# Class rows as full tiles outside the stacks, a new order of the products by query and by key, and rounded bias rows

## The chip, the cores and the metric

The kernel runs on all eight cores of one Trainium2 chip. Each core gets the token ids with its own batch first and computes the output of that batch. The time is the device time of the slowest core in microseconds, as the median of several runs. Engines are named PE (TensorE), PEld (its weight loads), DVE (VectorE), ACT (ScalarE), POOL (GpSimd) and SP (SyncE).

## The reference, cut to what matters

```python
h = take(embeddings, x) @ project_kernel                     # (8, 256, 256)
h = h + attn(layernorm(h))                                   # linear attention with relu, 32 heads of 8
n = layernorm(h)
qkv = (n @ W_qkv).reshape(B, N, 3, 16, 16); q, k, v = ...
sim = (unit(g) * unit(q[:, 5:])).sum(-1).mean(-1)            # over all heads, tokens from the sixth on
sim = (sim - sim.min()) / (sim.max() - sim.min())            # extrema over all eight batches
pos = sim > 0.9                                              # a class for each token
logits = einsum(q * scale, k)
# attention among tokens of the same class; every key may also be one of the 5 first tokens,
# and the 5 first queries take the mean of the attentions over both classes
h = h + (softmax of the masked logits @ v) @ W_proj + b_proj
```

The minimum and the maximum run over all eight batches. So each core computes the similarities of all eight batches, and the attention of its own batch alone.

## The kernel before

A loop over the eight batches computes the linear attention of each and its similarities. Query and key of the own batch (16 heads of 16 channels) are split into three bf16 parts; SP copies them with 24 transfers into the stacks `q_st` and `k_st`, 96 partitions high, in which one product over the partitions gives the logits of a head. Two more rows of the stacks (`ROW_CLASS`) hold the classes: their product adds a large negative number where query and key have different classes. Two further rows (`ROW_MAX`) of `q_st` take minus the maximum of each query, split in two bf16 terms, so that the second product of a head (by key) comes out less its maximum and the exponential needs no bias.

After the loop come these steps, each engine in the order written:

- PE ends the last batch. The bias row of the guided query, `gq_bias`, is added by a product with a row of ones. Then the mixed values are turned and multiplied, and the values `v` are made.
- The class chain. DVE takes the extrema of `sim_all` per partition. PE turns them, DVE reduces them (`exta`) and puts them on a 2x2 diagonal (`ext_diag`), PE spreads them over all partitions, DVE computes the threshold `thr` and the classes `pos`, and PE turns these into rows. DVE and ACT write them as class rows of head 0, two transfers copy them to the other heads. Between its steps PE multiplies ones (`keep_warm`; each float32 product shows as two records).
- `logits_of_parts` and `classes_added` give the logits of heads 0 to 3 by query, the former over the 96 rows, the latter over the two class rows. DVE takes the maximum over the keys of each head (`largest`). `first_logits` does the same for the 5 first queries of all heads, from `q_reg`, which POOL copies from the stack when all 24 transfers have landed; DVE takes the maximum, ACT the exponential, PE turns it and DVE copies it.
- From head 4 on `logits_by_query` makes one product of 98 rows. Three PSUM banks serve it in turn, so it waits for the maximum of three heads before. When a group of four heads has its maxima, they are split (by POOL, the last group by DVE), turned by PE (`send_max`), negated by ACT (`minus_max`), and an SP transfer puts them in the stack. Group 0 takes no transfer: its products by key get a second product with `pick` and `first_mrow`.
- `logits_by_key`, the exponential on ACT (`exps`), the products with the values (`weighted_values`), turning back (`to_tokens`), the normalisation on DVE and the output product. The lines of PE from `logits_by_query(4)` on give the order in which all these are mixed.

## Time and profile before

| | |
|---|---|
| median of three runs | 119.42 us (118.71, 119.42, 120.22) |
| the profiled execution | 118.89 us, span of the slowest core (core 5) 117.1 us |
| spans of the cores | 115.8 to 117.1 us |
| granted clock | 1.0 on six cores, 0.985 on cores 2 and 6 |
| busy on core 5 | PE 93%, DVE 68%, ACT 50%, POOL 34% |

The page's busy shares are means over the whole program. The change is in the last 38 us, from the end of the last batch on, and there the engines take turns. So the rows further down are from the time lines of single engines, in which a group of instructions stands with its start, its length, its count and, in brackets, the idle time before it and what ended it. A matmul's length holds its way through the array: what a row of equal products costs per piece is the distance between their starts, or the piece of the chain of waits divided by its count.

### The profile page before, as it was taken

How to read it: one execution, taken by the hardware profiler on the slowest of the kernel's cores; microseconds unless marked ns; L12 is line 12 of the kernel's file. 1: busy time of each engine (PE TensorE's matmuls, PEld its weight loads, DVE VectorE, ACT ScalarE, POOL GpSimd, SP SyncE). 2: the span in 40 equal slices, each digit the busy share in tenths (PEclk: the TensorE clock that was granted, in tenths of full speed). 3: DMA queues.
4: the chain of work that ended last, by engine and by line, in shares of the span. 5: the costliest groups of instructions: out<-in, count | busy, mean ns of one | idle time of the engine just before them, and what ended most of it. 6: DMA issues, size and time to landing. Idle time of an engine off the chain costs nothing.

```text
span 117.1 us, 2618 instructions; the slowest of 8 cores (115.8 to 117.1 us)
## 1 busy us (share of the span) xinstructions
PE 108.4 (93%) x989; PEld 87.4 (75%) x989; DVE 79.1 (68%) x265; ACT 59.0 (50%) x122; POOL 40.3 (34%) x62
## 2 busy tenths in 40 slices
PE   5959999999999999999999999899999999798881
PEld 5854788879998899999988999796976685352340
DVE  2253842973639999889399897988646699752242
ACT  1312245475717787467388664722541154749420
POOL 2688781068840895834074700000200111000000
PEclk9999999999999999999999999999999999999999
DMA  3797151098260010000016666663000000000002
GB/s 50 56 287 212 25 148 36 14 221 125 77 114 0 3 48 6 22 22 6 0 33 68 62 60 68 85 111 65 0 0 5 11 0 1 0 3 0 6 0 90
DMA packets 6956, 6.26 MB, mean 54 GB/s; under 512 B 813, under 2 KB 6176, under 8 KB 6944
## 3 DMA queue, kind: packets, MB, share of 16 engines
q1 hardware_dynamic: 5854, 4.64, 23.2%
q0 software_dynamic: 512, 1.05, 3.6%
q10 hardware_dynamic: 578, 0.41, 1.2%
q8 instruction: 8, 0.13, 0.5%
q14 instruction: 4, 0.03, 0.1%
HBM read 4.20 MB, written 0.26 MB: 38 GB/s over the span
## 4 chain that ended last, share of the span: by engine, by line
PE 77%; DVE 7%; DMA 6%; ACT 5%; issue 3%; SPq 0%; DVEq 0%
PE ps L1093 10%; PE ps L1159 8%; PE ps L1085 7%; PE ps L1126 7%; DMA aqkv<-in_attn_qkv_t 6%; PE ps L1100 5%; PE ps L1388 4%; PE ps L1057 4%; PE ps L1323 3%; PE ps L1134 2%; PE ps L1194 2%; ACT ex L616 2%; PE ps L1115 2%; PE ps L1217 2%; PE ps L1249 2%
## 5 line engine op out<-in xcount | busy, mean ns | idle before, releaser
L329 POOL DMA_INDIRECT emb<-in_embeddings,ids x16 | 15.7, 979 | 5.2 <-issue 2.7
L376 POOL TENSOR_TENSOR gq_part<-gq_part,gq_bias 128x544 f32<-128x544 f32 x6 | 8.2, 1364 | 17.4 <-ACT gq_part L491 17.4
L1057 PE MATMUL ps<-ones 128*128 128x128 f32 x66 | 11.6, 314 | 1.3 <-DVE kv L654 1.3
L498 ACT ACTIVATE kv<-ps,rs 128x512 f32<-128x512 f32 x16 | 10.7, 686 | 3.8 <-PE ps L1093 3.4
L616 ACT ACTIVATE ex<-ps 128x512 f32<-128x512 f32 x16 | 8.8, 602 | 5.7 <-PE ps L1372 4.1
L1057 PEld LDWEIGHTS ps<-ones 128*128 128x128 f32 x66 | 9.9, 220 | 2.1 <-DVE kv L654 1.3
L981 DVE TENSOR_REDUCE mx<-ps 128x2 f32<-128x512 f32 x16 | 9.9, 684 | 2.2 <-PE ps L1323 1.4
L1126 PE MATMUL ps<-vk,q_t 128*128 128x144 f32 x64 | 9.1, 286 | 0.0
L1126 PEld LDWEIGHTS ps<-vk,q_t 128*128 128x128 f32 x64 | 8.4, 190 | 0.0
L1093 PE MATMUL ps<-qkv_emb_hi,emb_t_hi 128*128 128x512 f32 x16 | 7.1, 442 | 0.2 <-DVE emb_t_lo L703 0.2
L792 DVE TENSOR_SCALAR den<-ps,eps_sd 128x32 f32<-128x32 f32 x16 | 3.3, 247 | 5.8 <-PE ps L1126 5.1
L508 ACT ACTIVATE mix_t_hi<-ps 128x512 fp32r<-128x512 f32 x7 | 4.2, 597 | 5.2 <-PE ps L1134 3.9
L477 ACT ACTIVATE gq_sq<-gq 128x512 f32<-128x512 f32 x7 | 4.4, 630 | 4.7 <-DVE gq L734 4.7
L1093 PE MATMUL ps<-qkv_emb_hi,emb_t_lo 128*128 128x512 f32 x16 | 6.3, 394 | 0.0
L1093 PE MATMUL ps<-qkv_emb_lo,emb_t_hi 128*128 128x512 f32 x16 | 6.3, 391 | 0.0
L423 POOL COPY q_reg<-q_st 96x20 bf16<-96x20 bf16 x4 | 0.6, 198 | 15.3 <-DMA k_st<-qk_parts 15.3
L1159 PE MATMUL ps<-gq_mix_hi,mix_t_hi 128*128 128x272 f32 x28 | 5.1, 303 | 0.6 <-ACT mix_t_hi L508 0.4
L429 POOL CAST mxs<-mx 128x8 bf16<-128x8 f32 x3 | 0.6, 189 | 14.6 <-DVE mx L981 14.6
L1388 PE MATMUL ps<-ex,v_st 128*32 128x261 f32 x64 | 5.0, 394 | 0.6 <-ACT ex L616 0.5
L804 DVE TENSOR_TENSOR mix<-ps,rden 128x256 f32<-128x256 f32 x14 | 5.3, 419 | 0.2
L1085 PE MATMUL ps<-gq_gram_hi,emb_t_hi 128*128 128x400 f32 (+1 forms) x16 | 5.3, 332 | 0.1
L504 ACT ACTIVATE q_t<-ps 128x512 f32<-128x512 f32 x8 | 4.8, 595 | 1.2 <-PE ps L1100 1.1
(252 smaller groups left out, 295.4 us busy)
## 6 DMA issues: line engine op xcount, KB each, us to landing
fqkv<-in_ffn_qkv SPq DMA_DIRECT2D x1, 768.0 KB
q_st<-qk_parts SPq DMA_DIRECT2D x12, 64.0 KB
k_st<-qk_parts SPq DMA_DIRECT2D x12, 64.0 KB
aqkv<-in_attn_qkv_t SPq DMA_DIRECT2D x1, 512.0 KB
aproj_b<-in_attn_proj_bias SPq DMA_DIRECT2D x1, 257.0 KB
fq<-in_ffn_qkv SPq DMA_DIRECT2D x1, 256.0 KB
aqkv<-in_attn_qkv_t ACTq DMA_DIRECT2D x1, 256.0 KB
emb<-in_embeddings,ids POOLq DMA_INDIRECT x16, 5.1
```

Of the source, the lines that this page charges most:

```text
L329: nc.gpsimd.indirect_dma_start(out=emb[:, n, :], out_offset=None, in_=embeddings, in_offset=bass.IndirectOffsetOnAxis(ap=ids[:, n:n + 1].b ...
L376: nc.gpsimd.tensor_tensor(gq_part[:, b % 3, :, :], gq_part[:, b % 3, :, :], gq_bias[:, :].unsqueeze(1).to_broadcast([P, T, GW]), ALU.add). ...
L498: nc.scalar.activation(kv[:, t, :, :, 0:QP].rearrange("p k j c -> p (k j) c"), ps[:, BK + t, :].rearrange("p (k c) -> p k c", c=QP), ACT.R ...
L616: nc.scalar.activation(ex[:, h // GH, h % GH, :, 0:S], ps[:, BL[h % 3], :].rearrange("p (t q) -> p t q", t=T), ACT.Exp).then_inc(ex_ready, 1)
L981: nc.vector.tensor_reduce(mx[:, g, j:T * GH:GH], ps[:, unit_bank(h), :].rearrange("p (t q) -> p t q", t=T), axis=AX.X, op=ALU.max).then_in ...
L1057: mm(ps[:, bank, 0:P], ones[:, :], ones[:, :], start=True, stop=True)
L1085: ins = mm(ps[:, BD + t, cols], emb_tile(b, t, e), gq_gram[w][:, cols], start=(e + w == 0), stop=(e == 1))
L1093: ins = mm(ps[:, BK + t, :], emb_tile(b, t, e), qkv_emb[w][:, C:3 * C], start=(e + w == 0), stop=(e == 1))
L1100: ins = mm(ps[:, BQ, m * S:(m + 1) * S], qkv_emb[w][:, m * P:(m + 1) * P], emb_t[e][:, b, :], start=(e + w == 0), stop=(e == 1))
L1126: ins = mm(ps[:, BN + t, k * (P + AH):(k + 1) * (P + AH)], q1_t[:, k, t * P:(t + 1) * P], vk[:, k, :], start=True, stop=True)
L1159: ins = mm(ps[:, BD + t, 0:GW], mix_t[e][:, k, t * P:(t + 1) * P], gq_mix[w][:, k, :], start=(b > 0 and e + w + k == 0), stop=(e == 1 and ...
L1388: ins = mm(ps[QP * j:QP * (j + 1), BPV[g], 0:NQ], v_st[:, t, GH * g + j, :], ex[:, g, j, t, :], start=(t == 0), stop=(t == T - 1))
```

## The change

- The classes no longer lie in the stack's first head. `q_cls` and `k_cls` are tiles of 128 partitions, zero outside the two class rows, and the separate class products (`classes_added`, `first_classes_added`) multiply these full tiles. Both transfers now fill the class rows of all 16 heads from them, and `class_in` is awaited ahead of the first product by key and not ahead of `logits_by_query(4)`.
- Heads 4 to 7 get their logits by query as heads 0 to 3 do: parts, then classes.
- `first_logits` is split. Its sixteen products of parts, with the waits for the 24 transfers (`stack_in`) and for POOL's copies (`qx_ready`), stand now right behind the value product, ahead of the extrema's transpose. The products of parts of head 0 and of heads 1 to 3 stand between the steps of the class chain, where ones were multiplied. The class products of heads 0 to 3 follow each other.
- Of 18 products of ones in this part 7 are left.
- `send_max`, `weighted_values`, `to_tokens` and `minus_max` have other places in the order of PE and ACT. Group 0 keeps its second product, groups 1 to 3 their transfer.
- The bias row is rounded into two float32r rows (ACT makes the first and a rounded row of ones in batch 5, DVE the remainder), and four products replace the two float32 ones.
- POOL fills three tiles more and has 14 fills and not 13.

```diff
--- before.py
+++ after.py
@@ -115,6 +116,8 @@
...
+        bias_row = pair("bias_row", [1, GW])
+        ones_row = sb("ones_row", [1, P], F32R)
@@ -166,11 +169,15 @@
...
-        q_reg = sb("q_reg", [ROW_MAX, FH, WIN], BF16)
...
+        q_cls = sb("q_cls", [P, S], BF16)
+        k_cls = sb("k_cls", [P, S], BF16)
+        reg_cls = sb("reg_cls", [P, WIN], BF16)
+        q_reg = sb("q_reg", [ROW_CLASS, FH, WIN], BF16)
...
-        first_mrow = sb("first_mrow", [P, S], BF16)
+        sub_mrow = sb("sub_mrow", [P, 1, S], BF16)
@@ -300,13 +307,13 @@
...
-            sp.dma_start(q_st[ROW_CLASS:ROW_MAX, 1:FH, 0:S],
-                         q_st[ROW_CLASS:ROW_MAX, 0:1, 0:S].to_broadcast([2, FH - 1, S])).then_inc(class_in, 16)
...
-            for g in range(1, NG):
+            sp.dma_start(q_st[ROW_CLASS:ROW_MAX, :, :],
+                         q_cls[ROW_CLASS:ROW_MAX, :].unsqueeze(1).to_broadcast([2, FH, S])).then_inc(class_in, 16)
...
+            for g in SENT:
...
-                             mrow[:, g, :]).then_inc(mrow_in[g - 1], 16)
+                             mrow[:, g, :]).then_inc(mrow_in[g], 16)
@@ -341,17 +348,18 @@
...
-            for i, (dst, value) in enumerate(((q_st[ROW_CLASS:ROW_MAX, 0, 0:REG], 0.0),
-                                              (q_st[ROW_CLASS:ROW_CLASS + 1, 0, 0:REG], 1.0),
+            for i, (dst, value) in enumerate(((q_cls[:, :].bitcast(F32), 0.0),
+                                              (k_cls[:, :].bitcast(F32), 0.0),
+                                              (reg_cls[:, :].bitcast(F32), 0.0),
+                                              (q_cls[ROW_CLASS:ROW_CLASS + 1, 0:REG], 1.0),
+                                              (reg_cls[ROW_CLASS:ROW_MAX, :], -1.0),
+                                              (reg_cls[ROW_CLASS:ROW_CLASS + 1, :], 0.0),
...
-                                              (k_st[ROW_CLASS:ROW_MAX, 0, 0:REG], 0.0),
...
-                                              (q_reg[ROW_CLASS:ROW_MAX, 0, :], -1.0),
-                                              (q_reg[ROW_CLASS:ROW_CLASS + 1, 0, :], 0.0),
@@ -539,6 +547,8 @@
...
+                    nc.scalar.activation(bias_row[0][:, :], gq_bias[0:1, :], ACT.Copy).then_inc(bias_hi, 1)
+                    nc.scalar.activation(ones_row[:, :], ones[0:1, :], ACT.Copy).then_inc(bias_hi, 1)
@@ -599,16 +609,16 @@
...
-            nc.scalar.activation(q_st[ROW_CLASS:ROW_MAX, 0, REG:S], ps[ROW_CLASS:ROW_MAX, 4, REG:S], ACT.Identity,
+            nc.scalar.activation(q_cls[ROW_CLASS:ROW_MAX, REG:S], ps[ROW_CLASS:ROW_MAX, 3, REG:S], ACT.Identity,
...
-            act.dma_start(k_st[ROW_CLASS:ROW_MAX, 1:FH, 0:S],
-                          k_st[ROW_CLASS:ROW_MAX, 0:1, 0:S].to_broadcast([2, FH - 1, S])).then_inc(class_in, 16)
+            act.dma_start(k_st[ROW_CLASS:ROW_MAX, :, :],
+                          k_cls[ROW_CLASS:ROW_MAX, :].unsqueeze(1).to_broadcast([2, FH, S])).then_inc(class_in, 16)
...
-                nc.scalar.activation(mrow[:, g, :] if g else first_mrow[0:2 * GH, :], ps[0:2 * GH, BM, 0:S], ACT.Copy,
+                nc.scalar.activation(sub_mrow[0:2 * GH, TAKEN.index(g), :] if g in TAKEN else mrow[:, g, :], ps[0:2 * GH, BM, 0:S], ACT.Copy,
@@ -629,16 +639,15 @@
...
-            for h in range(4):
+            for h in range(3):
...
-            for h in range(4, 6):
-                exps(h)
+            exps(3)
...
-            for h in range(6, 8):
+            for h in range(4, 7):
...
-            for h in range(8, FH):
+            for h in range(7, FH):
@@ -908,6 +917,9 @@
...
+            dve.wait_ge(bias_hi, 2)
+            nc.vector.tensor_tensor(bias_row[1][:, :], gq_bias[0:1, :], bias_row[0][:, :].bitcast(F32),
+                                    ALU.subtract).then_inc(bias_lo, 1)
@@ -971,7 +983,7 @@
...
-            nc.vector.tensor_scalar(k_st[ROW_CLASS:ROW_MAX, 0, REG:S], ps[ROW_CLASS:ROW_MAX, 5, REG:S], BIG,
+            nc.vector.tensor_scalar(k_cls[ROW_CLASS:ROW_MAX, REG:S], ps[ROW_CLASS:ROW_MAX, 4, REG:S], BIG,
@@ -1050,7 +1062,7 @@
...
-            WARM_VALUES, WARM_SUM, WARM_CLASS, WARM_MAX, WARM_STACK = 4, 3, 3, 1, 3
+            WARM_VALUES, WARM_CLASS, WARM_MAX = 2, 2, 1
@@ -1281,8 +1293,10 @@
...
+            pe.wait_ge(bias_lo, 1)
...
-                mm(ps[:, BD + t, 0:GW], ones[0:1, :], gq_bias[0:1, :], start=False, stop=False)
+                for part in bias_row:
+                    mm(ps[:, BD + t, 0:GW], ones_row[:, :], part[:, :], start=False, stop=False)
@@ -1311,29 +1325,33 @@
                 for t in range(T):
-                    ins = mm(ps[:, unit_bank(h), t * S:(t + 1) * S], q_st[ROW_CLASS:ROW_MAX, 0, t * P:(t + 1) * P],
-                             k_st[ROW_CLASS:ROW_MAX, 0, :], start=False, stop=(t == T - 1))
+                    ins = mm(ps[:, unit_bank(h), t * S:(t + 1) * S], q_cls[:, t * P:(t + 1) * P], k_cls[:, :],
+                             start=False, stop=(t == T - 1))
                 ins.then_inc(s1_mm, 1)
...
                 pe.wait_ge(max_ready, turn_of(h - GH if h < GH + 3 else h - 3))
-                if h == GH:
-                    pe.wait_ge(class_in, 32)
-                for t in range(T):
-                    ins = mm(ps[:, unit_bank(h), t * S:(t + 1) * S], q_st[0:ROW_MAX, h, t * P:(t + 1) * P],
-                             k_st[0:ROW_MAX, h, :], start=True, stop=True)
-                ins.then_inc(s1_mm, 1)
-            def first_logits():
+                if h < 2 * GH:
+                    logits_of_parts(h)
+                    classes_added(h)
+                else:
+                    for t in range(T):
+                        ins = mm(ps[:, unit_bank(h), t * S:(t + 1) * S], q_st[0:ROW_MAX, h, t * P:(t + 1) * P],
+                                 k_st[0:ROW_MAX, h, :], start=True, stop=True)
+                    ins.then_inc(s1_mm, 1)
+            def first_logits_of_parts():
                 for g in range(NG):
                     for j in range(GH):
-                        mm(ps[QP * j:QP * (j + 1), BR, 0:S], q_reg[0:ROW_CLASS, g * GH + j, :],
+                        mm(ps[QP * j:QP * (j + 1), BR, 0:S], q_reg[:, g * GH + j, :],
                            k_st[0:ROW_CLASS, g * GH + j, :], start=(g == 0), stop=False)
+            def first_classes_added():
                 for j in range(GH):
-                    ins = mm(ps[QP * j:QP * (j + 1), BR, 0:S], q_reg[ROW_CLASS:ROW_MAX, 0, :],
-                             k_st[ROW_CLASS:ROW_MAX, 0, :], start=False, stop=True)
+                    ins = mm(ps[QP * j:QP * (j + 1), BR, 0:S], reg_cls[:, :], k_cls[:, :], start=False, stop=True)
                 ins.then_inc(s1_mm, 1)
@@ -1353,20 +1371,21 @@
...
             def logits_by_key(h):
+                g, j = divmod(h, GH)
                 if h == 0:
-                    pe.wait_ge(mrow_ready, 1)
-                elif h % GH == 0:
-                    pe.wait_ge(mrow_in[h // GH - 1], 16)
+                    pe.wait_ge(class_in, 32)
+                if j == 0:
+                    pe.wait_ge(*((mrow_ready, g + 1) if g in TAKEN else (mrow_in[g], 16)))
                 if h == 2:
...
                 for t in range(T):
-                    if h < GH:
+                    if g in TAKEN:
                         mm(ps[:, BL[h % 3], t * S:(t + 1) * S], k_st[0:ROW_MAX, h, t * P:(t + 1) * P],
                            q_st[0:ROW_MAX, h, :], start=(t == 0), stop=False)
-                        ins = mm(ps[:, BL[h % 3], t * S:(t + 1) * S], pick[:, h, :], first_mrow[:, :],
+                        ins = mm(ps[:, BL[h % 3], t * S:(t + 1) * S], pick[:, j, :], sub_mrow[:, TAKEN.index(g), :],
                                  start=False, stop=(t == T - 1))
@@ -1425,42 +1444,40 @@
             ins.then_inc(v2_mm, 1)
+            pe.wait_ge(stack_in, 16 * NLOAD)
+            pe.wait_ge(qx_ready, NG)
+            first_logits_of_parts()
             keep_warm(WARM_VALUES, 1)
...
             mm(ps[:, 2, 0:2], ones[:, :], zpair[:, :], start=True, stop=False)
-            keep_warm(WARM_SUM, 1)
+            logits_of_parts(0)
             pe.wait_ge(exta_ready, 1)
             mm(ps[:, 2, 0:2], ones[0:2, :], ext_diag[:, :], start=False, stop=True).then_inc(extrema_mm, 1)
-            keep_warm(WARM_CLASS, 1)
+            for h in range(1, GH):
+                logits_of_parts(h)
             pe.wait_ge(const_dve, 7)
...
                 for t in range(T):
-                    ins = mm(ps[ROW_CLASS:ROW_MAX, 4 + i, t * P:(t + 1) * P], pos[:, t:t + 1].to_broadcast([P, 2]),
+                    ins = mm(ps[ROW_CLASS:ROW_MAX, 3 + i, t * P:(t + 1) * P], pos[:, t:t + 1].to_broadcast([P, 2]),
                              ident_bf[:, :], start=True, stop=True)
...
-            pe.wait_ge(stack_in, 16 * NLOAD)
-            for h in range(GH):
-                logits_of_parts(h)
+            keep_warm(WARM_CLASS, 2)
...
                 classes_added(h)
-                keep_warm(WARM_MAX if h else 0, BL[0])
-            pe.wait_ge(qx_ready, NG)
-            first_logits()
-            keep_warm(WARM_STACK, BL[0])
+            first_classes_added()
             logits_by_query(4)
-            send_max(0)
+            keep_warm(WARM_MAX, BL[0])
             logits_by_query(5)
...
             logits_by_query(6)
+            send_max(0)
             turn_first_exps()
@@ -1469,36 +1486,36 @@
             logits_by_query(9)
             logits_by_key(2)
             logits_by_query(10)
+            send_max(1)
             logits_by_key(3)
             logits_by_query(11)
-            send_max(1)
+            keep_warm(WARM_MAX, BPV[0])
             logits_by_query(12)
-            keep_warm(WARM_MAX, BPV[0])
             logits_by_query(13)
             weighted_values(0, 0)
             logits_by_query(14)
             weighted_values(0, 1)
+            send_max(2)
+            logits_by_query(15)
             logits_by_key(4)
             logits_by_key(5)
-            send_max(2)
-            logits_by_query(15)
             logits_by_key(6)
             logits_by_key(7)
             send_max(3)
             to_tokens(0, BT[0])
             weighted_values(1, 0)
-            weighted_values(1, 1)
             logits_by_key(8)
             logits_by_key(9)
             logits_by_key(10)
-            to_tokens(1, BT[1])
+            weighted_values(1, 1)
             logits_by_key(11)
             logits_by_key(12)
             logits_by_key(13)
+            to_tokens(1, BT[1])
+            logits_by_key(14)
             weighted_values(2, 0)
-            logits_by_key(14)
+            logits_by_key(15)
             weighted_values(2, 1)
-            logits_by_key(15)
             pe.wait_ge(mrow_ready, NG)
             pe.wait_ge(reg_ready, 4)
```

## Rows read from the trace of the kernel before

**Rows 1.** Spans of the cores: length, mean granted TensorE clock.
```profile
core 4: 116.4 us, clock 1.000
core 5: 117.1 us, clock 1.000
```

**Rows 2.** Chain of waits, core 5: start us, us, what with count.
```profile
78.09 0.86 PE ps L1145 x6
78.96 1.11 PE ps L1285 x4
...
96.72 0.11 PE ps L1367
...
99.87 0.61 PE ps L1372 x4
```

**Rows 3.** Time line of PE, core 5: start, us, line, out<-in, count [idle before].
```profile
83.94 1.05 PE L1057 MATMUL ps<-ones 128*128 128x128 f32 x8
85.22 0.27 PE L1431 MATMUL ps<-ident,ext 128*2 128x128 f32 x1 [0.23 <-DVE ext L953]
...
86.49 0.38 PE L1436 MATMUL ps<-ext_diag,ones 2*128 2x2 f32 x2
...
87.67 0.38 PE L1443 MATMUL ps<-ident_bf,pos 128*2 128x128 bf16 x4
...
88.96 0.60 PE L1314 MATMUL ps<-k_st,q_st 2*128 2x256 bf16 x4
...
91.39 0.62 PE L1332 MATMUL ps<-k_st,q_reg 96*32 96x256 bf16 x16
...
109.15 0.65 PE L1388 MATMUL ps<-ex,v_st 128*32 128x261 f32 x8 [0.47 <-ACT ex L616]
```

**Rows 4.** Time line of DVE, core 5.
```profile
85.84 0.22 DVE L964 TENSOR_SCALAR ext_diag<-ident,exta 2x2 f32<-2x2 f32 x1
...
87.17 0.30 DVE L970 TENSOR_SCALAR pos<-sim_all,ps,thr 128x2 bf16<-128x2 f32 x1
88.09 0.49 DVE L974 TENSOR_SCALAR k_st<-ps,k_class_bias 2x251 bf16<-2x251 f32 x1 [0.62 <-PE ps L1443]
89.39 2.49 DVE L981 TENSOR_REDUCE mx<-ps 128x2 f32<-128x512 f32 x4 [0.81 <-PE ps L1314]
92.28 0.42 DVE L988 TENSOR_REDUCE less_reg<-ps 128x1 f32<-128x256 f32 x1 [0.41 <-PE ps L1335]
93.35 1.89 DVE L981 TENSOR_REDUCE mx<-ps 128x2 f32<-128x512 f32 x3 [0.65 <-PE ps L1323]
...
95.45 4.87 DVE L981 TENSOR_REDUCE mx<-ps 128x2 f32<-128x512 f32 x8
101.05 0.69 DVE L981 TENSOR_REDUCE mx<-ps 128x2 f32<-128x512 f32 x1 [0.73 <-PE ps L1323]
```

**Rows 5.** Time line of ACT, core 5.
```profile
65.56 0.63 ACT L477 ACTIVATE gq_sq<-gq 128x512 f32<-128x512 f32 x1 [0.65 <-DVE gq L734]
...
95.21 2.59 ACT L616 ACTIVATE ex<-ps 128x512 f32<-128x512 f32 x4 [1.28 <-PE ps L1369]
97.69 0.36 ACT L611 ACTIVATE mrow<-ps 8x256 bf16<-8x256 f32 x1
...
104.47 3.73 ACT L616 ACTIVATE ex<-ps 128x512 f32<-128x512 f32 x7 [1.59 <-PE ps L1372]
```

**Rows 6.** Time line of POOL (GpSimd), core 5.
```profile
92.21 0.20 POOL L431 TENSOR_TENSOR mxs<-mx,mxs 128x8 bf16<-128x8 f32 x1
```

**Rows 7.** Time lines of PE and of POOL, core 4.
```profile
83.23 1.05 PE L1057 MATMUL ps<-ones 128*128 128x128 f32 x8
...
83.80 0.64 POOL L423 COPY q_reg<-q_st 96x20 bf16<-96x20 bf16 x4 [17.35 <-DMA k_st<-qk_parts]
```

**Rows 8.** Core 2: one stretch (busy us of each engine, granted clock), then DVE.
```profile
90.00:95.00 5.00, 5.00 (x43) 3.69 (x32) 2.84 (x8) 0.88 (x3) 0.39 (x2) 0.66 0.01 3
...
92.55 0.69 DVE L981 TENSOR_REDUCE mx<-ps 128x2 f32<-128x512 f32 x1 [1.58 <-PE ps L1323]
```

More of the change, by code:

```diff
@@ L75, in lm_tower @@
         BU, BL = (0, 1, 6, 7), (3, 4, 5)
+        SENT, TAKEN = (1, 2, 3), (0,)
         BM, BR = 2, 5
@@ L214, in lm_tower @@
             "eps_ready", "den_ready", "rden_ready", "mix_ready", "mixt_tr", "mix_hi", "mix_lo")
-        part_saved, part_biased = sems("part_saved", "part_biased")
+        part_saved, part_biased, bias_hi, bias_lo = sems("part_saved", "part_biased", "bias_hi", "bias_lo")
         gq_mm, gq_saved, sq_ready, nrm2_ready, nrm_ready, rnrm_ready, cos_ready, sim_ready = sems(
@@ L234, in lm_tower @@
         exr_ready, exr_tr, exr_put = sems("exr_ready", "exr_tr", "exr_put")
-        mrow_in = [sem(f"mrow_in{g}") for g in range(1, NG)]
+        mrow_in = {g: sem(f"mrow_in{g}") for g in SENT}
         s2_mm, ex_ready, pv_mm, pv_ready, tok_tr, rsum_ready, tok_ready, reg_ready = sems(
@@ L239, in lm_tower @@
             "resid_ready", "attt_tr", "att_saved", "pv_last", "out_mm", "last_ready", "out_stored")
-        NCONST = 15
+        NCONST = 16
         NLOAD = 2 * KC * sum(RUNS)
@@ L654, in _ @@
             nc.vector.memset(kv[:, :, :, :, QP:VW], 1.0).then_inc(const_dve, 1)
-            nc.vector.memset(first_mrow[:, :], 0.0).then_inc(const_dve, 1)
+            nc.vector.memset(sub_mrow[:, :, :], 0.0).then_inc(const_dve, 1)
             nc.vector.memset(pick[:, :, :], 0.0).then_inc(const_dve, 1)
```

## Prediction

> **What bounds the kernel now.** I read first the spans of the cores [rows 1]: core 5 ends last, at 117.1 us, and core 4 is the example of a core that comes a little earlier. The profiled execution took 118.89 us, so 1.8 us lie around the span; the median of the three runs shown is 119.42, 0.5 above it. Then the chain of waits, for what one product of a run on TensorE (PE) costs and for where the first key product behind a transferred row starts [rows 2]. Then the time lines of the part that the change rewrites, from 79 us on. Up to there it touches only GpSimd's constants and two small rows.
>
> On core 5 the last similarity product, the value product and eight warming records end at 84.99; the extrema are transposed at 85.22. A ping-pong of small steps follows between PE and VectorE (DVE): the 2x2 diagonal is ready at 86.06, but PE multiplies it only at 86.49, as the warming of `WARM_SUM` stands ahead; the classes are ready at 87.47 and turned at 87.67, again behind warming [rows 3, 4]. Class rows are put by 88.58 [rows 4], while PE still makes eight products of parts until about 89.0; the first class is added at 88.96 and DVE takes its first maximum at 89.39 [rows 3, 4]. From here to 101.74 DVE takes 16 maxima, the first rows' maximum and two copies. Its busy stretches are 2.49, 0.42, 1.89, 4.87 and 0.69, with the copies between the third and the fourth, and idle are 0.4 before the first rows' maximum, 0.65 before the fifth and 0.73 before the last [rows 4]: 1.8 us in which PE was late with a product. In the end the exponentials of ScalarE (ACT) wait for this: two groups of four, the first at 95.21 and the ninth at 104.47 [rows 5]; the last weighted values, which wait for ACT, start at 109.15 [rows 3].
>
> **Part 1, bias rows.** Two float32 products of one row (four records) take 1.11 us on the chain; four rounded ones of 272 columns replace them, at 0.14 each by the six of the same width before them (0.86): 0.57 [rows 2]. The transposes behind them need the mix from DVE as well, so not all of the 0.54 need come through. I take 0.4 (ends 0 and 0.54). The rows are made by two small ACT instructions, for which nothing of this width has a row; between 0.2 and 0.4 us each by the smallest and the eight-row ones. ACT is idle 0.65 just after their place [rows 5], and SyncE's queue is then still issuing the first parts' transfers, which stand ahead of the one that is delayed, so I cost them at nothing; if that cover were gone, 0.7 us. DVE's remainder (0.2 to 0.4) stands where DVE waits for PE anyway; PE's new wait for it comes some two products later and has nothing late to wait for. GpSimd's constants are one more fill ahead of its gathers: 0.3 us, with nobody waiting.
>
> **Part 2, the class chain.** The four waits each have an answer. The transpose of the extrema stays at 85.22: ahead of it stand now sixteen products for the first rows (0.55 us, 91.39 to 91.94 [rows 3]) and four warming records (0.43) in place of eight (0.85), 0.98 in all behind a start at 83.94, so 84.92 [rows 3]. The diagonal's product can start at about 86.10, as only one pair of bf16 products (0.22, at 0.11 each [rows 2]) is ahead: 0.39 earlier. The classes are then ready at 87.08; the six other products of parts end at about 87.1, so the turn comes at 87.12 and not 87.67: 0.55. Class rows are put at 88.03. Now nothing stands in between, since the parts are done: the first class is added at 88.07 and not 88.96. DVE's first maximum starts at 88.5 and not 89.39: **0.9 us**. Full-height class tiles cost what short ones do in columns: 0.11 a product [rows 2] against 0.6 for four with their tail [rows 3]; gain or loss 0.1 at most.
>
> **Part 3, DVE without gaps.** The four class additions follow without warming between them (8 x 0.11 = 0.9 us), the first rows' classes 0.22: PE is through at 89.2, and DVE finishes four maxima at 91.0 (88.5 + 2.49). So the first rows' maximum follows at once (to 91.41), and heads 4, 5 and 6, whose logits are now parts plus classes (four products, 0.44 and not 0.22), are on PE by 90.95. They no longer wait for the copied class rows; these are awaited ahead of the first product by key, 92.6, 4.6 us after the rows are put, where a row's transfer needs 1.8 (part 4). The fifth maximum starts at 91.41 and not 93.35, the seventh ends at 93.24, the copies at 93.55. PE then alternates product by query (0.22) and by key (0.44), 0.66 a step, DVE needs 0.61; three banks of lead bridge that, and the only blocking wait, sending group 1, needs maxima at 94.16 plus 0.53 for GpSimd's split [rows 4, 6]. The remaining nine maxima take 9 x 0.61 = 5.5: the last ends at **99.04 and not 101.74**, 2.7 us earlier. This is 0.9 plus the 1.8 of gaps.
>
> **Part 4, what of it reaches the end.** First exponential: product by key 92.6 + 0.44 + 0.17 = 93.2, against 95.21 [rows 5]. Row of group 1: sent at 94.7, ACT writes it after the third exponential, 95.10 to 95.46 (before 97.69), the transfer needs 1.8 (98.05 to the product at 99.87 [rows 2, 5]), so 97.3, hidden behind weighted values that run until 97.6. Group 2's row: 98.3 on ACT, landed 100.1. ACT does heads 4 to 6 from 98.4 to 99.98, row 3 until 100.34, head 7 until 100.90. PE waits for head 7 (a new stall of 0.5 us), then half of the weighted values (0.58), then key 8: its exponential starts at 101.95 and not 104.47, 2.5 earlier. Group 3's row has landed by 102.2, before it is wanted at 103.1. Eight exponentials at 0.53 (seven took 3.73 [rows 5]) end at 106.2, and the last weighted values start at 106.25 and not 109.15: 2.9 earlier, and behind them the order is unchanged. **Core 5: 0.4 + 2.9 = 3.3 us**, to 113.8.
>
> **Part 5, a wait that moves.** The stacks' 24 transfers and GpSimd's four copies were wanted at 91.4; the sixteen first products now stand ahead of the extrema. On core 5 the copies end at 83.09, before 83.54 (83.94 less 0.4). On core 4 they start only at 83.80 and end at 84.44, and its warming starts at 83.23 [rows 7], 82.83 after part 1. So PE waits 1.6 us there, of which 0.3 is slack against the extrema (85.22 less 84.92): 1.3 us lost, and the whole class chain behind it. Core 4: 116.4 - 3.3 + 1.3 = 114.4. Four of eight cores would wait, the others under 1 us. The slowest core is then core 4, and the gain 117.1 - 114.4 = **2.7 us**. With 1.8 around it 116.2, and 0.5 for the median: **116.7**.
>
> **Rule against trace.** On core 2 the mean granted clock from 90 to 95 us was 0.66, so 3.4 us at half (1.2 of 2.4 GHz), behind two-row class products, 32-column products and warming; the fifth maximum waited 1.58 us there and not 0.65, and PE's row has no idle in this stretch [rows 8]. The Trainium skill, page "TensorE: Matmul & The Clock Gate", part 1, says that the default state is throttled and that sustained activity releases it. By that rule the removal of warming speaks against this change, with 1.3 us as its price by rival (a); that a PE that the trace shows busy was throttled too is what the trace adds.
>
> **Rivals.** (a) *The clock falls in the class stage on the core that ends last.* For it: the change takes out some 22 warming records (2.4 us), and leaves gaps up to 0.6 us around the first sent maxima. Against it: wide products stand in for them and the two-row ones are gone. Price: between the 0.9 that the fifth maximum waited longer and the 1.7 that 3.4 us at half clock take from PE [rows 8], 1.3. Time 118.0, chance 0.2. (b) *The stacks land early on every core*, so part 5 costs nothing: 113.8 + 1.8 + 0.5 = 116.1, or 115.4 if part 1 and the first-row gaps give all. Chance 0.15. (c) *The gain stops at DVE*: the maxima end 2.7 earlier, but the exponentials wait for row transfers and for the late key products. ACT has 16 x 0.53 + 4 x 0.36 = 9.9 us of work from 93.2 and I give it 13.0, so 3.1 us of waits are already in; if one transfer more is exposed (1.8 us less its slack of 0.9 for group 3), the gain is 1.8: 117.6. Chance 0.12. (d) *Slower*: the PE clock falls and stays half through the alternation. A step is then 1.32 us against DVE's 0.61 and costs 0.7. Slower by 2% begins at 121.8, 5.1 above the forecast, so from eight of the twelve steps on (122.3); all twelve give 125.1. For it only the fall on core 2, which ended after 3.4 us; against it that the alternation is of wide products that follow each other closely. Chance 0.08. (e) *The edit does nothing*, because DVE's gaps come back elsewhere: 119, chance 0.03.
>
> **How the numbers follow.** My forecast keeps 0.42. A change of about 2% (2.4 us) is what a measurement of this kernel can tell from none, so the line lies at 117.0, close to my 116.7. Faster: nearly all of (b), 0.35 of the forecast's 0.42, a little of (a) and (c), 0.57. Slower 0.08. Same 0.35. Range: from 115.4, case (b) with the high ends, to 118.8, case (a) with 0.7 for part 1 uncovered; (d) and (e) stay out.
>
> **What would show it.** Right: on most cores the first maximum begins 1.3 us earlier, DVE has no idle over 0.2 between it and the last; the products for the first rows wait for GpSimd's copies on a core whose transfers land late; the ninth exponential starts near 101.5. Wrong: the extrema's transpose waits on most cores; a half clock between 87 and 100 on the last core; an ACT idle over 1 us that ends on a row's transfer; or a DVE idle of 0.5 in the alternation, which would mean that PE's step and not DVE's bounds.

## The result

The kernel after takes **115.18 us** (median of four runs, 114.84 to 115.67), the kernel before in the same comparison 119.42. One of the four runs of the kernel before was in a slow state (121.32 us) and is left out of that median, and all times, ratios and counts from here on are of fast runs alone. The ratio is 0.9646 with a 95% interval of 0.9558 to 0.9734. On the second chip, beside the experiments, it was 0.9724 (0.9611 to 0.9838). The forecast was 116.7 and faster. The direction holds; the time is 1.5 us below the forecast and 0.2 us below the low end of the range.

The profiled execution took 115.26 us. Spans and granted clock of some cores:

```profile
core 2: 112.6 us, clock 0.995
...
core 4: 112.7 us, clock 0.996
...
core 6: 112.2 us, clock 0.997
core 7: 113.4 us, clock 1.000
```

Core 7 ended last. Of PE's time line on core 7 these are the steps of [rows 3], then of its chain of waits those of [rows 2]:

```profile
83.16 0.62 PE L1349 MATMUL ps<-k_st,q_reg 96*32 96x256 bf16 x16
...
84.37 0.27 PE L1453 MATMUL ps<-ident,ext 128*2 128x128 f32 x1
...
85.26 0.38 PE L1458 MATMUL ps<-ext_diag,ones 2*128 2x2 f32 x2
...
86.38 0.38 PE L1466 MATMUL ps<-ident_bf,pos 128*2 128x128 bf16 x4
...
87.34 1.05 PE L1328 MATMUL ps<-k_cls,q_cls 128*128 128x256 bf16 x8
...
88.55 0.39 PE L1321 MATMUL ps<-k_st,q_st 96*128 96x256 bf16 x2
...
90.85 0.28 PE L1369 MATMUL ps<-ident_bf,mxs 128*8 128x128 bf16 x2 [0.36 <-POOL mxs L439]
...
100.15 0.65 PE L1407 MATMUL ps<-ex,v_st 128*32 128x261 f32 x8 [0.51 <-ACT ex L626]
...
105.52 0.65 PE L1407 MATMUL ps<-ex,v_st 128*32 128x261 f32 x8
```

```profile
77.64 0.88 PE ps L1157 x6
78.53 0.69 PE ps L1299 x4
...
87.40 0.35 PE ps L1328 x2
```

The bias products take 0.69 us on the chain and not 1.11. For the rest take the start of what follows the value product as the zero, 83.94 on core 5 before and 83.16 here, and compare distances from it. The diagonal's product follows 2.10 us after the zero (before 2.55), the classes' turn 3.22 (3.73), and the first class is added 4.18 after it, where it was 5.02. Head 4 is on PE at 88.55, the first sent maxima come at 90.85 behind 0.36 us of idle. The one new stall stands at 100.15: the weighted values of group 1 wait 0.51 us for the eighth exponential.

DVE on core 7, against [rows 4]:

```profile
84.99 0.22 DVE L976 TENSOR_SCALAR ext_diag<-ident,exta 2x2 f32<-2x2 f32 x1
...
85.94 0.29 DVE L982 TENSOR_SCALAR pos<-sim_all,ps,thr 128x2 bf16<-128x2 f32 x1
86.80 0.49 DVE L986 TENSOR_SCALAR k_cls<-ps,k_class_bias 2x251 bf16<-2x251 f32 x1 [0.57 <-PE ps L1466]
87.78 2.48 DVE L993 TENSOR_REDUCE mx<-ps 128x2 f32<-128x512 f32 x4 [0.49 <-PE ps L1328]
90.18 0.41 DVE L1000 TENSOR_REDUCE less_reg<-ps 128x1 f32<-128x256 f32 x1
90.51 1.88 DVE L993 TENSOR_REDUCE mx<-ps 128x2 f32<-128x512 f32 x3
92.30 0.38 DVE L1006 COPY ex<-ps 128x80 f32<-128x80 f32 x2
92.60 5.69 DVE L993 TENSOR_REDUCE mx<-ps 128x2 f32<-128x512 f32 x9
```

From the first maximum at 87.78 to the last at 98.29 are 10.51 us, before 12.35. No idle is left in brackets behind the first row. The forecast, on the scale of core 5, had the last maximum end at 99.04. The two zeros are 0.78 apart (83.94 less 83.16), and 98.29 + 0.78 is 99.07.

ACT, against [rows 5]:

```profile
92.51 1.93 ACT L626 ACTIVATE ex<-ps 128x512 f32<-128x512 f32 x3 [0.98 <-PE ps L1388]
...
99.53 0.57 ACT L626 ACTIVATE ex<-ps 128x512 f32<-128x512 f32 x1
101.16 4.12 ACT L626 ACTIVATE ex<-ps 128x512 f32<-128x512 f32 x8 [1.06 <-PE ps L1391]
```

The ninth exponential begins at 101.16, on the old scale 101.94 (forecast 101.95, before 104.47), and the weighted values of the last group at 105.52, on the old scale 106.30 (forecast 106.25, before 109.15). ACT is idle 1.06 us ahead of the ninth. This idle ends on a product of PE (`PE ps L1391`) and not on the landing of a row; the run "keys first" below takes it up.

Of part 5, the wait of the first products for GpSimd's copies, this is the only larger case in this execution, on core 0. Below it stand the copies on core 4:

```profile
83.19 0.62 PE L1349 MATMUL ps<-k_st,q_reg 96*32 96x256 bf16 x16 [0.81 <-POOL q_reg L431]
```

```profile
79.81 0.62 POOL L431 COPY q_reg<-q_st 96x20 bf16<-96x20 bf16 x4 [13.48 <-DMA k_st<-qk_parts]
```

On core 4 the copies had started at 83.80 in the kernel before [rows 7]. Here they start at 79.81 and are through long before they are wanted at 82.33, and the core spans 112.7 us where the forecast had 114.4. Of the other cores only core 2 waits, 0.21 us.

### The profile page after: what moved, and what is told of

It is laid out like the page before. It is cut to its first block, busy times and chain, and to the rows that moved or that the text cites. A ratio compares the mean times of both kernels' runs of the same rounds, so it can differ in the third digit from the quotient of the medians.

```text
span 113.4 us, 2595 instructions; the slowest of 8 cores (112.2 to 113.4 us)
## 1 busy us (share of the span) xinstructions
PE 105.8 (93%) x975; PEld 85.9 (76%) x975; DVE 79.3 (70%) x266; ACT 59.7 (53%) x124; POOL 40.6 (36%) x63
## 4 chain that ended last, share of the span: by engine, by line
PE 75%; DVE 9%; DMA 6%; issue 3%; ACT 3%; SPq 1%; POOL 0%; DVEq 0%
PE ps L1105 10%; PE ps L1171 9%; PE ps L1097 7%; PE ps L1138 7%; DMA fq<-in_ffn_qkv 6%; PE ps L1112 5%; PE ps L1407 4%; PE ps L1146 3%; PE ps L1206 3%; PE ps L1391 2%; DVE mx L993 2%; PE ps L1127 2%; ACT ex L626 2%; PE ps L1340 2%; PE ps L1261 2%
## 5 line engine op out<-in xcount | busy, mean ns | idle before, releaser
L1069 PE MATMUL ps<-ones 128*128 128x128 f32 x44 | 8.5, 336 | 1.3 <-DVE kv L663 1.3
L1069 PEld LDWEIGHTS ps<-ones 128*128 128x128 f32 x44 | 7.3, 242 | 1.7 <-DVE kv L663 1.3
L1112 PE MATMUL ps<-emb_t_hi,qkv_emb_hi 128*128 128x256 f32 x16 | 5.3, 332 | 0.0
```

The lines of the kernel that those rows point to most:

```text
L1069: mm(ps[:, bank, 0:P], ones[:, :], ones[:, :], start=True, stop=True)
L1112: ins = mm(ps[:, BQ, m * S:(m + 1) * S], qkv_emb[w][:, m * P:(m + 1) * P], emb_t[e][:, b, :], start=(e + w == 0), stop=(e == 1))
```

## The experiments

The "median core" is the median span over all cores and executions of a kernel; "under 0.99" counts the cores with a mean granted clock below that. Interval and ratio are against the kernel before on the same chip; the row "before" is the median of its 38 executions on all chips. "On the chain" means on the chain of waits that ends last.

| kernel | time us | ratio (95%) | median core us | under 0.99 |
|---|---|---|---|---|
| before | 118.98 | 1 | 115.95 | 50 of 304 |
| after, second chip | 115.44 | 0.9724 (0.9611 to 0.9838) | 112.9 | 0 of 32 |
| before, bias rows | 119.18 | 1.0016 (0.995 to 1.0082) | 115.7 | 11 of 48 |
| before, no warming | 119.84 | 1.0087 (1.0042 to 1.0132) | 117.0 | 72 of 72 |
| before, class tiles | 117.57 | 0.9896 (0.9833 to 0.9959) | 115.2 | 0 of 32 |
| before, four transfers more | 119.0 | 1.0019 (0.9972 to 1.0066) | 115.9 | 11 of 64 |
| after, four transfers more | 116.3 | none | 113.6 | 0 of 16 |
| after, first products late | 114.91 | 0.9659 (0.9585 to 0.9732) | 112.8 | 0 of 32 |
| after, keys first | 114.33 | 0.9615 (0.9529 to 0.9701) | 112.1 | 0 of 32 |
| after, old order | 116.17 | 0.9754 (0.9677 to 0.983) | 113.75 | 0 of 32 |
| after, 98 rows | 117.64 | 0.9851 (0.9784 to 0.9917) | 114.8 | 21 of 32 |
| after, short class products | 119.84 | 1.0052 (1.0011 to 1.0093) | 116.55 | 60 of 64 |
| after, no warming | 116.52 | 0.977 (0.9702 to 0.9837) | 112.75 | 9 of 32 |

**The kernel after again**, for the comparisons on that chip.

> The kernel after as it is, for comparison on this chip: 115.2 us, -3.5%; clock at full on all cores up to 110 us; on some cores the first products wait up to 0.8 us for the stacks.

115.44 us, clock as expected. The first products waited 0.92 us on core 0 and 1.03 on core 4, a little longer than expected, and not at all on the other six.

**Short class products in the kernel after.**

```diff
-    q_cls[:, t * P:(t + 1) * P], k_cls[:, :],
+    q_cls[ROW_CLASS:ROW_MAX, t * P:(t + 1) * P], k_cls[ROW_CLASS:ROW_MAX, :],
```

and the same for `reg_cls`.

> The kernel after with the class products over the two class rows alone (of the same tiles) and not over 128 rows. My theory: products cost by columns, 0.11 to 0.135 each, and time is within 0.3 us; the granted clock may fall on some cores in 87 to 92 as on cores 2 and 6 of the kernel before. Rival (height keeps the clock): half clock for 3.4 us on two or more cores, and +1 us if one of them ends last.

The whole gain is gone: 4.4 us more than the kernel after, and 60 of 64 cores had a lower clock. The rival is right, and by far more than it said. PE and then DVE on core 6, which ended last, and two stretches of that core (busy us of PE, PEld, DVE, ACT, POOL, then the granted clock):

```profile
87.10 1.04 PE L1328 MATMUL ps<-k_cls,q_cls 2*128 2x256 bf16 x8
...
88.29 0.39 PE L1321 MATMUL ps<-k_st,q_st 96*128 96x256 bf16 x2
88.61 0.39 PE L1328 MATMUL ps<-k_cls,q_cls 2*128 2x256 bf16 x2
88.93 0.62 PE L1069 MATMUL ps<-ones 128*128 128x128 f32 x2
...
87.52 2.49 DVE L993 TENSOR_REDUCE mx<-ps 128x2 f32<-128x512 f32 x4 [0.48 <-PE ps L1328]
...
94.12 0.69 DVE L993 TENSOR_REDUCE mx<-ps 128x2 f32<-128x512 f32 x1 [0.57 <-PE ps L1328]
```

```profile
90.00:95.00 5.00, 5.00 (x21) 2.36 (x22) 3.31 (x8) 0.84 (x2) 0.51 (x3) 0.50 0.01 1
95.00:100.00 5.00, 5.00 (x28) 3.28 (x26) 2.41 (x4) 2.76 (x5) 0.27 (x2) 0.56 0.01 3
```

And the same steps of PE in the kernel after, on core 7:

```profile
88.78 0.38 PE L1328 MATMUL ps<-k_cls,q_cls 128*128 128x256 bf16 x2
89.00 0.39 PE L1069 MATMUL ps<-ones 128*128 128x128 f32 x2
89.22 0.38 PE L1321 MATMUL ps<-k_st,q_st 96*128 96x256 bf16 x2
```

Two things are to be seen. While the clock is still full, a pair of tall products follows its tall neighbour at 0.22 us (88.78 to 89.00), a pair next to a short one at 0.32 (88.29 to 88.61 to 88.93). So a change between 2 rows and 96 or 128 costs 0.1 us, and PE's row shows it as busy; a change between 96 and 128 rows costs nothing (89.00 to 89.22). Then the clock is at half for all of the stretch from 90 to 95 and nearly all from 95 to 100, though from 94.02 on the products are tall again. A step of one product by query and one by key takes 1.28 us and DVE idles 0.57 to 0.70 before each of the next maxima (`0.57` in its row), where it idled nowhere.

Idle of PE is not what differs. On core 6 here PE was busy for 1.95 of the 2.5 us from 82.5 to 85; on core 0 of the kernel after it was busy for 1.73 of them, and that core kept a mean clock of 1.000. What the height changes in PE so that the clock falls, the pauses at each change or the rows in use, is not shown.

**The class tiles alone, in the kernel before.** Separate class products over 128 rows, order and warming as before. The cut shows the product alone; the class tiles, their fills and the two copies from them come with it, as in the kernel after.

```diff
-    q_st[ROW_CLASS:ROW_MAX, 0, t * P:(t + 1) * P], k_st[ROW_CLASS:ROW_MAX, 0, :],
+    q_cls[:, t * P:(t + 1) * P], k_cls[:, :],
```

> The kernel before with the class tiles alone: rows of classes in tiles of 128 partitions, separate class products over the full height, copies to 16 heads; order of PE, warming, waits and bias as before. From the run with short tiles in the kernel after (half clock on all but one core) the theory is that the height of these products holds the clock and the order takes DVE's gaps: the half clock of cores 2 and 6 is gone, DVE's gaps of 0.4, 0.65 and 0.7 us stay, time -1.0 to 0 us. Rival: the tiles are the gain, -3 us or more. Rival: the clock falls on some cores all the same, time as before.

A little better than the better end of my theory: 117.57, 1.0% less by the ratio, and no core of 32 under 0.99. Two neighbouring warming pairs of the class stage in the kernel before, with one class pair between them, then the same here, then DVE here, all on core 5:

```profile
89.50 0.49 PE L1057 MATMUL ps<-ones 128*128 128x128 f32 x2
...
90.23 0.49 PE L1057 MATMUL ps<-ones 128*128 128x128 f32 x2
```

```profile
88.74 0.39 PE L1061 MATMUL ps<-ones 128*128 128x128 f32 x2
...
89.18 0.39 PE L1061 MATMUL ps<-ones 128*128 128x128 f32 x2
```

```profile
88.72 2.49 DVE L985 TENSOR_REDUCE mx<-ps 128x2 f32<-128x512 f32 x4 [0.71 <-PE ps L1318]
...
92.00 1.89 DVE L985 TENSOR_REDUCE mx<-ps 128x2 f32<-128x512 f32 x3 [0.46 <-PE ps L1327]
...
99.69 0.69 DVE L985 TENSOR_REDUCE mx<-ps 128x2 f32<-128x512 f32 x1 [0.73 <-PE ps L1327]
```

The gap before the first rows' maximum is gone, since each of the three steps of class pair and warming pair is 0.44 us (88.74 to 89.18) and no longer 0.73 (89.50 to 90.23). The gap before the fifth maximum is 0.46 (0.65 before), the last 0.73 as it was. So the height gives 0.75 us on the median core. The time of the slowest falls by more, 1.2 us by the ratio and 1.4 by the medians: it lies 2.4 us above the median core and no longer 3.0. The tiles alone are a third of the whole gain.

**No warming in the kernel before**: `WARM_VALUES` to `WARM_STACK` set to 0.

> The kernel before without the 18 products of ones behind the value product, all else as it was. My theory: warming stood on the chain twice (diagonal 0.4 us, turn of the classes 0.2 us) and made DVE's gaps of 0.4 and 0.65 us, so first maximum 0.5 us earlier (parts still stand ahead of the class) and last maximum 1.2 to 2 us earlier, time -1.2 to -1.8 us, if the clock holds. Rival 1, the clock needs it: half clock for 3.4 us or more between 85 and 95 on most cores, time 0 to +2 us. Rival 2, the moved products of parts are what counts: time within 0.5 us.

Rival 1: 0.9% slower, every one of 72 cores lost its clock. Core 5:

```profile
82.50:85.00 2.50, 1.38 (x12) 1.07 (x11) 1.70 (x11) 1.70 (x4) 0.62 (x4) 1.00 0.01 2
85.00:87.50 2.50, 1.44 (x10) 1.08 (x10) 1.01 (x4) 0.79 (x2) 0.00 (x0) 0.65 0.00 0
87.50:90.00 2.50, 2.50 (x13) 1.51 (x13) 0.55 (x2) 0.46 (x1) 0.00 (x0) 0.50 0.03 5
```

PE is idle for 1.12 of the 2.5 us from 82.5 to 85, and the mean clock is still 1.00 there. In the next stretch it is 0.65, and from 87.5 on PE is at half clock. Here idle is what comes before the fall.

**No warming in the kernel after**: all three constants 0.

> The kernel after without its 7 products of ones in this part. My theory: they stand in gaps, so -0.2 to 0 us as long as the clock holds. Rival: the clock falls to half on some cores between 84 and 92, +1 to +2 us.

The median core is 0.15 us earlier, as the seven products cost next to nothing; but 9 of 32 cores fell, and the time is 116.52, 1.1 us more. The rival is right for the time.

**98 rows for heads 4 to 7 in the kernel after.**

```diff
-    if h < 2 * GH:
-        logits_of_parts(h)
-        classes_added(h)
-    else:
+    if h == GH:
+        pe.wait_ge(class_in, 32)
+    if True:
```

Behind it stands the product of 98 rows, which is now taken for every head.

> The kernel after, but heads 4 to 7 by query as one product of 98 rows from the stacks, so product 4 waits again for the copied class rows. My theory: the rows are put near 87.3 in the frame of the core that ended last and need some 3 us, PE would start product 4 at 88.55 and stands until about 90.3, DVE wants it at 90.5: first gap of DVE 0 to 0.5 us, and PE gives back 0.88 us; time 0 to +0.6 us against the kernel after. Rival, the wait is what the change was worth: +1.5 us.

2.2 us more than after: more than the rival said. DVE's writing of the class rows, then PE and DVE on core 1:

```profile
86.22 0.49 DVE L986 TENSOR_SCALAR k_cls<-ps,k_class_bias 2x251 bf16<-2x251 f32 x1 [0.57 <-PE ps L1464]
...
87.75 0.29 PE L1352 MATMUL ps<-k_cls,reg_cls 128*32 128x256 bf16 x4
90.24 0.38 PE L1338 MATMUL ps<-k_st,q_st 98*128 98x256 bf16 x2 [2.20 <-DMA k_st<-k_cls]
...
90.66 1.32 DVE L993 TENSOR_REDUCE mx<-ps 128x2 f32<-128x512 f32 x2 [0.64 <-PE ps L1338]
```

The rows are put by 86.71 and the product that waits for their copies starts at 90.24, 3.5 us later (3.5 to 3.7 on all eight cores). PE stands 2.20 us, DVE loses 0.64 there, and on 21 of 32 cores the mean clock is under 0.99. In the profiled execution all eight cores stand 2.2 to 2.3 us; five of them fall to half clock behind it, three do not. The median of the 21 is 115.2 and that of the others 114.1: 1.2 us for the wait itself, 1.1 for the clock.

**Four transfers more ahead of the last part's**, in both kernels.

```diff
+    if part == 2:
+        for i in range(AGAIN):
+            sp.dma_start(spare[8 * i:8 * (i + 1), :, :], qk_parts[0:96, i, 0, :]).then_inc(stack_in, 16)
```

`AGAIN` is 4, and the waits for the transfers count them too.

> The kernel before with four transfers more (12 of 16 heads each, into a tile that is free by then) ahead of the last part's, awaited with the 24. Nothing computed changes. My theory: the landing of the stacks moves 1.5 to 2.5 us later, which the kernel before has as slack (copies end at 83.1, wanted at 88.0 and 91.4): time within 0.3 us.

> The kernel after with the same four transfers more. My theory (part 5): the first products stand ahead of the extrema and wait for the landing; copies that ended at 80.4 to 83.1 end 1.5 to 2.5 later, so most cores wait, the slowest core loses 1 to 2.3 us against the kernel after: time 116.2 to 117.5. Rival, that the landing is not on the path: within 0.3 us of 115.2.

Before: no change, though the copies of core 4 started at 84.30. After: PE waited on seven of eight cores, 0.47 to 2.35 us, on core 6 longest. POOL on core 4 of the former, PE on core 6 of the latter:

```profile
84.30 0.62 POOL L428 COPY q_reg<-q_st 96x20 bf16<-96x20 bf16 x4 [18.11 <-DMA k_st<-qk_parts]
```

```profile
84.27 0.62 PE L1354 MATMUL ps<-k_st,q_reg 96*32 96x256 bf16 x16 [2.35 <-POOL q_reg L436]
```

The median core is 0.7 us later. There is no interval, as only two executions stand behind it; they took 116.69 and 115.89. The wait is on the path after, and was not before. So part 5 is shown as a mechanism; its size, about 0.9 us for four transfers, rests on these two.

**First products late in the kernel after.**

```diff
-    pe.wait_ge(stack_in, 16 * NLOAD)
-    pe.wait_ge(qx_ready, NG)
-    first_logits_of_parts()
-    keep_warm(WARM_VALUES, 1)
+    keep_warm(2 * WARM_VALUES, 1)
...
+    pe.wait_ge(stack_in, 16 * NLOAD)
     logits_of_parts(0)
...
+    pe.wait_ge(qx_ready, NG)
+    first_logits_of_parts()
     first_classes_added()
```

> The kernel after with the sixteen first products, and the wait for GpSimd's copies, moved back behind the class products of heads 0 to 3; the wait for the transfers stands ahead of the parts of head 0; four products of ones more keep the distance. My theory: DVE has four maxima (2.5 us) to take before it wants the first rows, so the 0.55 us on PE there is hidden, and cores whose transfers land late lose nothing: -0.8 to 0 us against the kernel after, by which core ends last. Rival: PE is the bound there, product by query 4 comes 0.55 us later and so does everything: +0.5 us.

114.91 against 115.44, the median core the same (112.8 against 112.9). The slowest core gains and the middle one does not, as it must be if only late landings are avoided. The ratios' intervals overlap, so 0.5 us is what the medians say and no more. One of the four executions of the kernel after on this chip had a core at 115.0 us with a clock of 1.000; whether its transfers landed late was not traced.

**Bias rows alone, in the kernel before.**

> The kernel before with the rounded bias rows alone (part 1). My theory: the bias products take 0.7 us on the chain and not 1.1, all steps behind them come 0.4 us earlier, time -0.4 us (-0.3%); the two ACT rows and the DVE remainder show in their time lines with no one waiting for them. Rival: the rows are not hidden, time 0 to +0.7 us.

The time did not move beyond its interval; the median core is 0.25 us earlier. The four products take 0.69 us on the chain of core 5 and 0.70 on that of core 7, where the two took 1.11 [rows 2]. The interval reaches from 0.6 us less to 1.0 more, so 0.4 us in the time is neither shown nor excluded.

**The old order of PE from query 8 on, and of ACT, in the kernel after.**

> The kernel after with the old order of PE from the product by query 8 on, and the old order of ACT's exponentials and rows. My theory: the front (class chain, DVE without gaps up to head 9 or so) stays, the rest comes a little later: the row of group 1 is sent after the fourth key product and the third group's after two keys, so exponentials wait longer for landings: +0.3 to +1.0 us against the kernel after. Rival (the gain lies in the new order): +2 us or more. Rival: the order does nothing, within 0.2 us.

0.7 us more than after, the median core 0.85: in the range of my theory. The new order from there on is a fifth of the gain.

**Products by key of heads 8 and 9 ahead of the weighted values of group 1**, in the kernel after.

```diff
     to_tokens(0, BT[0])
+    logits_by_key(8)
+    logits_by_key(9)
     weighted_values(1, 0)
-    logits_by_key(8)
-    logits_by_key(9)
     logits_by_key(10)
```

> The kernel after with the products by key of heads 8 and 9 ahead of the weighted values of group 1 and not behind their first half. In the trace after ACT idles 1.06 us before the ninth exponential, while PE waits 0.51 us for the eighth. My theory: the ninth exponential follows the eighth at once (1 us earlier) but PE is busy 4.9 of 5 us behind it, so the end gains what PE waited, 0.4 us. Rival 1: ACT is the bound, 1.0 us. Rival 2: the row of group 2 has not landed, 0 us.

**114.33 us, the fastest of all**: 1.1 less than the kernel after, 0.8 on the median core. The ratios' intervals overlap, but the slowest of its four executions (114.94) is faster than the fastest of the kernel after on this chip (115.16). ACT on core 5:

```profile
99.36 2.23 ACT L626 ACTIVATE ex<-ps 128x512 f32<-128x512 f32 x4
101.89 2.58 ACT L626 ACTIVATE ex<-ps 128x512 f32<-128x512 f32 x5 [0.30 <-PE ps L1391]
```

The ninth exponential is the second of the first row and follows the eighth at once; one idle of 0.30 is left. So the row of group 2 had landed (rival 2 is out), and the gain is nearer to rival 1 (ACT is the bound) than to my 0.4. In the kernel after PE's row was busy for 4.97 of the 5 us from 100 to 105 on core 5, and PE was no bound there all the same.

## Why the prediction was right in its direction and short in its size

- **Part 1** (0.4 us): 0.42 on the chain. Right. In the time of the slowest core alone it can't be seen.
- **Part 2** (0.9 us): 0.83 at the first maximum. The chain's steps came as written, 0.45 and 0.51 us where 0.39 and 0.55 stood. One sentence in it was wrong: that full-height tiles "gain or loss 0.1 at most". Short products cost 0.1 at each change of height, and their clock on top. The tiles alone gave the kernel before 1.2 us by the ratio, and the run with short ones in the kernel after took back all of the 3.5%.
- **Part 3** (2.7 us at the last maximum): right to 0.03 us on the scale of core 5. But it holds only as long as PE has its clock: with short class products it was lost on 60 of 64 cores, and DVE idled before its maxima again. One price in it was short: the copies of the class rows need 3.5 us and not the 1.8 of another transfer. The 4.6 us that were there for them covered it.
- **Part 4** (2.5 us at the ninth exponential, 2.9 at the last weighted values, 3.3 with part 1): right in its steps, with the stall at the eighth exponential as forecast (0.51 for 0.5). The median core went from 115.95 to 112.9, 3.05 us. That this stall was worth removing, 1.1 us by the run "keys first", the forecast did not see.
- **Part 5** (1.3 us lost): the failed step. The mechanism is there (four transfers more cost 0.7 us on the median core after, nothing before). The size was taken from one core of one execution, as if core 4 were late in every one: a wait of 1.6 us. In the two profiled executions of the kernel after the longest waits were 0.81 (core 0) and 1.03 (core 4), and core 4 did not wait at all in the first. The slowest core loses about 0.5 by the run with the late first products.
- **The 0.5 for the median**: it was added because the profiled execution before lay that much below the median. The profiled execution after (115.26) lies at the median, so this is 0.5 of the 1.5 us missed. The other 1.0 is the span of the slowest core, 113.4 in place of 114.4.
- **Missing from the sum**: what the slowest of eight is. In 38 executions of the kernel before, 31 had a core at a mean clock under 0.99, and in 29 of these one such core ended last; their median is 119.12, that of the other seven 118.19. Such cores spanned 117.1 us, the others 115.8. The kernel after has none in 64. I took the half clock of cores 2 and 6 [rows 8] as a risk for the kernel after, as rival (a), and not as a cost in the kernel before that the change removes. The median of all 38 is 118.98, 0.8 above that of the seven, so about 0.8 us of the gain is such a cost. The run with the class tiles alone shows that it goes with the short products. Core 5 of the profiled execution was late at a clock of 1.000, for a reason that was not looked for, so the profile hid it.
- Together: the median over all eight executions of the kernel after is 115.31, 3.7 us below 118.98. Of these 3.05 are on the median core, and 0.6 are that the slowest now lies 2.4 us above it and not 3.0: the clock less what the stacks cost. The two chips alone say 4.2 (of 119.4) and 3.3. How this 0.6 divides was not measured. The loss taken too large and the gain left out both put the forecast too high; only the gain on the median core, 0.25 short of its 3.3, worked the other way.
- **Rule against trace.** In the runs without warming, idle of PE came ahead of the fall to half clock: 1.12 us in one piece on core 5 of the kernel before, 0.58 on core 7 of the kernel after, and a second 0.58 there about where it fell. In the run with short class products the clock fell with PE's row busy, and 128 rows of which 126 are zero held it where 2 rows did not. The Trainium skill, page "TensorE: Matmul & The Clock Gate", part 1, says that sustained activity releases the clock; by that rule the runs without warming come out as they did, and the fall with PE busy does not follow from it alone.

## What to carry to other kernels

When the time is that of the slowest of several cores, read the clock of every core over several executions before summing a chain on one: a fall on one core in six is a cost of the kernel as it is. Try products of a few rows that stand between tall ones padded with zero rows: here they cost the same columns, avoided the 0.1 us at each change of height and kept the clock. And when an engine comes out of a reorder without gaps, look for the next one's first gap: here the products by key of two heads, moved ahead of a wait, gave 1.1 us more.

## What the runs showed of the hardware that was not expected

- At full clock a pair of bf16 products of 256 columns and 2 rows stands 0.32 us from a neighbour of 96 or 128 rows, while pairs of 96 and 128 rows follow each other after 0.22. Whether the height or the place of the two rows (partitions 96 and 97) makes it was not tried.
- With 2-row products among tall ones PE fell to half clock on 60 of 64 cores, without any idle in its row for the four us before on core 6, and stayed there for some 10 us on that core. With 128-row tiles that hold zeros in all but two rows it kept 2.4 GHz: no core under 0.99 among 64 in the kernel after and 32 in the kernel before with these tiles. Without warming the tiles did not keep it everywhere (9 of 32 under 0.99).
- Behind an idle of PE of 2.2 to 2.3 us five of eight cores fell to half clock in the profiled execution, and three kept the full one; over four executions 21 of 32 cores had a mean under 0.99.
- A product that waits for the copies of two rows to 16 heads starts 3.5 us after the rows are written.
